# w_down kept unscaled and in one part; its scales on VectorE, the sum with x by accumulating DMAs and GpSimd

**Profile.** How to read it: one execution, slowest core, us unless ns; L and a number is a source line. 1 busy time by engine, 2 the same in 40 slices (tenths; PEclk the granted TensorE clock), 3 DMA queues, 4 the chain that set the end, 5 groups by cost and what they waited for, 6 DMA issues and landing times.

```text
span 91.9 us, 1733 instructions
## 1 busy us (share of the span) xinstructions
PE 76.6 (83%) x549; PEld 37.5 (41%) x556; DVE 75.4 (82%) x163; ACT 68.8 (75%) x127; POOL 59.2 (64%) x59
## 2 busy tenths in 40 slices
PE   3998589779785899999999999999969779897830
PEld 1432131143223363636546363644636446442310
DVE  2068979889698879999998999999899999798840
ACT  6187333895998998998999899899978898833300
POOL 2002975859999997987979798797979353420000
PEclk9999999999999999999999999999999999999998
DMA  1999999999000003032030303113030320300372
GB/s 34 259 334 350 366 408 398 387 386 359 30 0 0 0 4 118 7 114 87 27 114 0 114 4 121 76 38 114 0 114 0 121 93 21 114 4 0 118 279 74
DMA packets 6490, 11.92 MB, mean 130 GB/s; under 512 B 752, under 2 KB 1264, under 8 KB 6480
## 3 DMA queue, kind: packets, MB, share of 16 engines
q1 hardware_dynamic: 6480, 11.79, 36.0%
HBM read 7.59 MB, written 4.19 MB: 128 GB/s over the span
## 4 chain that ended last, share of the span: by engine, by line
PE 46%; DVE 22%; POOL 9%; issue 9%; DMA 5%; ACT 3%; POOLq 1%; SPq 0%; DVEq 0%
PE bank L710 14%; PE bank L753 13%; PE bank L771 9%; DMA mix<-mix_stack 5%; PE bank L724 4%; POOL xs L373 4%; DVE amax L613 4%; DVE mix L532 3%; DVE amax L504 3%; POOL xs L371 2%; PE bank L734 2%; DVE bank L509 2%; DVE glu L499 2%; PE bank L804 2%; DVE res L521 2%
## 5 line engine op out<-in xcount | busy, mean ns | idle before, releaser
L373 POOL TENSOR_TENSOR xs<-y,row_sb 128x1024 f32<-128x1024 bf16 x14 | 30.5, 2182 | 1.0 <-ACT y L407 1.0
L753 PE MATMUL bank<-wd,qiT 128*128 128x512 bf16 x83 | 21.5, 388 | 3.1 <-ACT qiT L436 2.1
L410 ACT ACTIVATE xs<-xs,rscales 128x512 f32<-128x512 f32 x32 | 21.4, 722 | 1.6 <-DVE rscales L495 1.6
L710 PE MATMUL bank<-x_sb,blocks 32*32 32x512 f32 (+1 forms) x136 | 19.0, 650 | 0.4 <-DVE blocks L563 0.4
L771 PE MATMUL bank<-wgu,qT 128*128 128x256 bf16 x128 | 17.1, 275 | 1.9 <-ACT qT L453 1.1
L613 DVE TENSOR_REDUCE amax<-xs 128x2 f32<-128x1024 f32 x14 | 16.9, 1208 | 0.0
L349 POOL TENSOR_TENSOR glu<-glu,row_sb 128x256 f32<-128x256 f32 x15 | 10.9, 727 | 7.6 <-ACT glu L431 7.6
L771 PEld LDWEIGHTS bank<-wgu,qT 128*128 128x128 bf16 x128 | 12.0, 96 | 8.8 <-ACT qT L453 2.9
L753 PEld LDWEIGHTS bank<-wd,qiT 128*128 128x128 bf16 x90 | 7.6, 96 | 18.0 <-ACT qiT L436 10.3
L453 ACT ACTIVATE qT<-bank 128x1024 bf16<-128x1024 f16 x14 | 14.2, 1015 | 0.0
L354 POOL TENSOR_TENSOR xi<-inter,row_sb 128x256 f32<-128x256 bf16 x15 | 10.1, 676 | 4.3 <-DVE inter L514 4.3
(11 more groups left out here) (70 smaller groups left out, 73.5 us busy)
## 6 DMA issues: line engine op xcount, KB each, us to landing
x_sb<-x SPq DMA_DIRECT2D x16, 256.0 KB, 9.4
out<-res SPq DMA_DIRECT2D x15, 256.0 KB, 2.0
wgu<-w_gate_up SPq DMA_DIRECT2D x2, 512.0 KB, 7.2
wd<-w_down SPq DMA_DIRECT2D x1, 512.0 KB, 5.1
row_sb<-rows SPq DMA_DIRECT2D x1, 512.0 KB, 7.2
mix<-mix_stack SPq DMA_DIRECT2D x1, 396.0 KB, 4.2
row_sb<-rows SPq DMA_DIRECT2D x1, 384.0 KB, 8.9
row_sb<-rows SPq DMA_DIRECT2D x1, 256.0 KB, 5.2
```

What stands on the lines that cost most here:

```text
L373: nc.gpsimd.tensor_tensor(xs[:, c % XS_BUFS], y[:, c % Y_BUFS, :].unsqueeze(1).broadcast_to((P, 2, H)), inv_gu, ALU.mult).then_inc(xs_done, 1)
L410: nc.scalar.activation(xs[:, c % XS_BUFS, half, :], xs[:, c % XS_BUFS, half, :], ACT.Copy, bias=ROUND_MAGIC, scale=gu_scale(rscales, c, ha ...
L710: last = nc.tensor.matmul(mixed[quarter, :], blocks[quarter, 0:C, c], x_sb[quarter, c, cut], start=True, stop=True)
L753: last = nc.tensor.matmul(down_bank(c), qiT[:, c % 2, i, :], top_half(wd[:, n, i]), start=(n == 0 and i == 0), stop=(n == PARTS - 1 and i ...
```

**Old kernel.**

| | before |
|---|---|
| time, median of 3 | 93.29 us |
| the profiled execution: time, span | 93.7 us, 91.9 us |
| busy: TensorE, VectorE, ScalarE, GpSimd | 83%, 82%, 75%, 64% |
| TensorE, w_down, L753 (x83 recorded) | 388 ns each |
| GpSimd for a tile: L373, L349, L354 | 2182, 727, 676 ns |
| VectorE, sum with x, L521 | 744 ns |
| store of a tile, 256 KB: issue to landing, median | 2.0 us |

**Computes.**

```python
# x (64, 32, 512), cond (64, 128); all f32 unless said
att   = softmax(mlp(cond))                          # (64, 8)
agg_w = einsum('bk,koi->boi', att, weight)          # a 32x32 mix for each batch
agg_b = att @ bias_k
y     = (einsum('boi,bih->boh', agg_w, x) + agg_b[:, :, None]).astype(bfloat16)

def dynamic_quant(v, inv):                          # per row
    vs = v.astype(float32) * inv
    scale = maximum(max(abs(vs), axis=-1) / 127, 1e-8)
    return clip(round(vs / scale), -127, 127), scale

qg, sg = dynamic_quant(y, inv_gate);  qu, su = dynamic_quant(y, inv_up)
gate = (qg @ w_gate.T) * sg * s_wgate               # w_gate, w_up: (256, 512)
up   = (qu @ w_up.T) * su * s_wup
inter = clip(silu(gate) * up, -10, 10).astype(bfloat16)
qi, si = dynamic_quant(inter, inv_inter)
out = x + (qi @ w_down.T) * si * s_wdown            # w_down: (512, 256), whole numbers
```

**Modification.** w_down is no longer multiplied by its scales nor split at the start. VectorE takes the maximum of its low halves, which joins the flag; w_down is split on GpSimd only if the flag is not zero. The flag then chooses one or three parts for w_down as well. VectorE's operation on each down product becomes `down * si * s_wdown`. For tiles 0 to 11, GpSimd's queue issues one accumulating DMA for each four tiles, which adds the products to x in SBUF, and one store of 1 MB follows each. For tiles 12 to 14 GpSimd makes the sum. For tile 15 VectorE scales and then adds, half by half.

```diff
-    XS_BUFS, Y_BUFS, RES_BUFS, XI_BUFS = 4, 4, 4, 3
+    XS_BUFS, Y_BUFS, XI_BUFS = 4, 4, 3
+    GROUP = 4
+    GROUPS = T // GROUP - 1
+    BY_DMA = GROUPS * GROUP
+    RES_BUFS = 2 * GROUP
...
         def _(sp):
-            for c in range(T - 1):
-                wait_tile(sp, res_done, c)
-                sp.dma_start(out_tiles[c], res[:, c % RES_BUFS, :]).then_inc(out_stored[c % RES_BUFS], 16)
+            for g in range(GROUPS):
+                tiles = slice(g * GROUP, (g + 1) * GROUP)
+                sp.wait_ge(x_added[g], 16)
+                sp.dma_start(out_tiles[tiles].rearrange("t p h -> p t h"), x_sb[:, tiles, :]).then_inc(out_stored, 16)
+            for c in range(BY_DMA, LAST):
+                sp.wait_ge(added, c - BY_DMA + 1)
+                sp.dma_start(out_tiles[c], x_sb[:, c, :]).then_inc(out_stored, 16)
...
         def _(pool):
-            pool.wait_ge(wd_in, 16)
-            pool.wait_ge(swd_in, 16)
-            for i in range(IC):
-                nc.gpsimd.tensor_tensor(wd[:, 0, i, :], wd[:, 0, i, :], swd, ALU.mult).then_inc(wd_scaled, 1)
-            pool.wait_ge(wd_scaled, 1)
-            split_wd(nc.gpsimd, 1, 0).then_inc(wd_split_pool, 1)
-            pool.wait_ge(wd_split_dve, 1)
-            split_wd(nc.gpsimd, 2, 1).then_inc(wd_split_pool, 1)
...
+            def add_group(g):
+                tiles = slice(g * GROUP, (g + 1) * GROUP)
+                first = g * GROUP % RES_BUFS
+                wait_tile(pool, res_done, (g + 1) * GROUP - 1)
+                pool.dma_start(x_sb[:, tiles, :], res[:, first:first + GROUP, :], accum_op=ALU.add).then_inc(x_added[g], 16)
...
+                done = s - LAG["res"]
+                if 0 < done and done % GROUP == 0:
+                    add_group(done // GROUP - 1)
             weigh_silu(LAST - 1)
             smooth_inter(LAST - 1)
+            add_group(GROUPS - 1)
+            for c in range(BY_DMA, LAST):
+                wait_tile(pool, res_done, c)
+                nc.gpsimd.tensor_tensor(x_sb[:, c, :], x_sb[:, c, :], res[:, c % RES_BUFS, :], ALU.add).then_inc(added, 1)
...
-            def add_x(c):
+            def scale_down(c):
                 wait_tile(dve, down_done, c)
-                if c >= RES_BUFS:
-                    dve.wait_ge(out_stored[c % RES_BUFS], 16 * (c // RES_BUFS))
+                if c >= RES_BUFS and c % GROUP == 0:
+                    dve.wait_ge(x_added[c // GROUP - RES_BUFS // GROUP], 16)
                 nc.vector.scalar_tensor_tensor(out=res[:, c % RES_BUFS, :], in0=down_bank(c), scalar=inter_scale(scales, c),
-                                               in1=x_sb[:, c, :], op0=ALU.mult, op1=ALU.add).then_inc(res_done, 1)
+                                               in1=swd, op0=ALU.mult, op1=ALU.mult).then_inc(res_done, 1)
...
-            dve.wait_ge(wd_scaled, 2)
-            split_wd(nc.vector, 1, 1).then_inc(wd_split_dve, 1)
+            dve.wait_ge(wd_in, 16)
+            for i in range(IC):
+                nc.vector.tensor_reduce(low_sum[:, WGU_LOADS + i:WGU_LOADS + i + 1], wd_low_halves(i), AX_X, ALU.max).then_inc(wd_low_done, 1)
...
-            dve.wait_ge(wd_split_pool, 1)
-            split_wd(nc.vector, 2, 0).then_inc(wd_split_dve, 1)
+            dve.wait_ge(swd_in, 16)
...
             for n, half in enumerate(LAST_HALVES):
                 dve.wait_ge(last_down_done, n + 1)
-                nc.vector.scalar_tensor_tensor(out=res[:, b, half], in0=last_down_ps[n][:, half], scalar=inter_scale(scales, T - 1),
-                                               in1=x_sb[:, T - 1, half], op0=ALU.mult, op1=ALU.add).then_inc(last_res_done, 1)
+                scaled = last_down_ps[n][:, half]
+                nc.vector.scalar_tensor_tensor(out=scaled, in0=scaled, scalar=inter_scale(scales, LAST), in1=swd[:, half],
+                                               op0=ALU.mult, op1=ALU.mult).then_inc(last_scaled, 1)
+                dve.wait_ge(last_scaled, n + 1)
+                nc.vector.scalar_tensor_tensor(out=x_sb[:, LAST, half], in0=scaled, scalar=1.0, in1=x_sb[:, LAST, half],
+                                               op0=ALU.mult, op1=ALU.add).then_inc(last_res_done, 1)
...
-            def down(c, between=None):
+            def down(c, parts, between=None):
...
-                for n in range(PARTS):
+                for n in range(parts):
                     for i in range(IC):
```

More of the change, by code:

```diff
@@ L110, in adaln_ffn_kernel @@
         blocks = sb("blocks", [P, C + 1, QUAD])
-        low_sum = sb("low_sum", [P, WGU_LOADS])
+        LOW_SUMS = WGU_LOADS + IC
+        low_sum = sb("low_sum", [P, LOW_SUMS])
         split_flag = sb("split_flag", [1, 1], I32)
@@ L192, in adaln_ffn_kernel @@
         wgu_split = sem("wgu_split")
[L193 to L197, removed]
+        wd_split = sem("wd_split")
+        wd_low_done = sem("wd_low_done")
+        x_added = [sem(f"x_added_{g}") for g in range(GROUPS)]
+        out_stored = sem("out_stored")
+        added = sem("added")
         mix_done = sem("mix_done")
@@ L227, in adaln_ffn_kernel @@
         last_down_done = sem("last_down_done")
+        last_scaled = sem("last_scaled")
         last_res_done = sem("last_res_done")
@@ L264, in weigh @@
             return nc.vector.scalar_tensor_tensor(out=product, in0=value, scalar=1.0, in1=weights, op0=ALU.mult, op1=ALU.mult)
[L266 to L271, removed]
         def bias_of(c):
@@ L278, in low_halves, with wd_low_halves @@
             return flat.rearrange("p (n two) -> p n two", two=2)[:, :, 0]
+        def wd_low_halves(i):
+            return wd[:, 0, i, :].bitcast(U16).rearrange("p (n two) -> p n two", two=2)[:, :, 0]
         block = ctx.enter_context(nc.Block())
@@ L306, in _ @@
                 load_x(t)
-            for c in range(T - 1):
-                wait_tile(sp, res_done, c)
-                sp.dma_start(out_tiles[c], res[:, c % RES_BUFS, :]).then_inc(out_stored[c % RES_BUFS], 16)
+            for g in range(GROUPS):
[5 more added lines that the diff above has]
+                sp.dma_start(out_tiles[c], x_sb[:, c, :]).then_inc(out_stored, 16)
             for n, half in enumerate(LAST_HALVES):
                 sp.wait_ge(last_res_done, n + 1)
-                sp.dma_start(out_tiles[T - 1][:, half], res[:, (T - 1) % RES_BUFS, half]).then_inc(last_stored, 16)
-            for b in range(RES_BUFS):
-                sp.wait_ge(out_stored[b], 16 * len(range(b, T - 1, RES_BUFS)))
+                sp.dma_start(out_tiles[LAST][:, half], x_sb[:, LAST, half]).then_inc(last_stored, 16)
+            sp.wait_ge(out_stored, 16 * (GROUPS + LAST - BY_DMA))
             sp.wait_ge(last_stored, 16 * len(LAST_HALVES))
@@ L344, in split_wgu @@
                         nc.gpsimd.tensor_tensor(rest, whole, top_half(whole), ALU.subtract).then_inc(wgu_split, 1)
+                    for part in range(1, PARTS):
+                        if part > 1:
+                            pool.wait_ge(wd_split, part - 1)
+                        whole, rest = (wd[:, n].rearrange("p c n -> p (c n)") for n in (part - 1, part))
+                        nc.gpsimd.tensor_tensor(rest, whole, top_half(whole), ALU.subtract).then_inc(wd_split, 1)
                 pool.end_ifs()
@@ L623, in _ @@
                 if has(s, "res"):
-                    add_x(s - LAG["res"])
+                    scale_down(s - LAG["res"])
             gate(LAST - 1)
@@ L651, in _ @@
             for c in range(LAST - 3, LAST):
-                add_x(c)
-            b = (T - 1) % RES_BUFS
-            dve.wait_ge(out_stored[b], 16 * ((T - 1) // RES_BUFS))
+                scale_down(c)
             for n, half in enumerate(LAST_HALVES):
                 dve.wait_ge(last_down_done, n + 1)
-                nc.vector.scalar_tensor_tensor(out=res[:, b, half], in0=last_down_ps[n][:, half], scalar=inter_scale(scales, T - 1),
-                                               in1=x_sb[:, T - 1, half], op0=ALU.mult, op1=ALU.add).then_inc(last_res_done, 1)
+                scaled = last_down_ps[n][:, half]
[4 more added lines that the diff above has]
+                                               op0=ALU.mult, op1=ALU.add).then_inc(last_res_done, 1)
         @block.tensor
@@ L735, in turn_inter @@
                 last.then_inc(tri_done, 1)
-            def down(c, between=None):
+            def down(c, parts, between=None):
                 wait_tile(pe, qiT_done, c)
-                if c == 0:
-                    pe.wait_ge(wd_split_pool, 2)
-                    pe.wait_ge(wd_split_dve, 2)
+                if c == 0 and parts > 1:
+                    pe.wait_ge(wd_split, PARTS - 1)
                 if c < LAST - 2:
@@ L748, in down @@
                     pe.wait_ge(qT_up_done, UP_HALVES)
-                for n in range(PARTS):
+                for n in range(parts):
                     for i in range(IC):
-                        if between and (n, i) == (PARTS - 1, IC - 1):
+                        if between and (n, i) == (parts - 1, IC - 1):
```

(15 more changed lines are left out.)

**After the run.** Change in run time: +4.1%.

The changed kernel takes 97.38 us (96.82 to 98.27), against 93.29 us before: a ratio of 1.0408, 95% interval 1.0308 to 1.0508. It is slower by 4.1 us, and outside the predicted range. A median is of all executions of a kernel; a ratio leaves out the slow ones, more than 1.5% above the kernel's fastest.

A forecast was written before the change was run, and what follows sets the result against it. VectorE was to replace TensorE as the full pipeline's limit, with GpSimd's late sums setting the tail: -1.8 + 1.7 us and a little off for overlap gave 93.1 us, range 91.7 to 95.6.

The forecast's parts named there:

- the accumulating DMA would hide behind GpSimd's sums: Kernel's end: if the third accumulating DMA's adding is quick, its path hides behind GpSimd's late sums; nothing charged.
- The bound of 8 us: Third accumulating DMA, kernel's end: only if adding 1 MB takes 8 us or more does it end the kernel.
- strongest way to slower: Kernel's end: third accumulating DMA issued about 80 us, 2 MB of stores start near 89, end about 95.5 us.
- The gain: Full pipeline: VectorE becomes the limit at about 3.85 us a tile; 0.2 us on some nine tiles, about 1.8 us.
- counted nothing: First tiles: the splitting of w_down goes, but GpSimd's smoothing sets them, so no gain was counted.
- The tail: Kernel's end: GpSimd's three sums, 1.497 us for each, end at 90.2 us, 1.7 us after the old last sum.
- either way: Kernel's end: a store of 256 KB lands in 2.0 us, before and after the change.
- The last tile's two operations: VectorE's last half costs about 1 us more, last matmuls about 1 us less; stays under GpSimd's sums.

**Why the prediction was wrong.**

**The main cause.** The change is slower because its third accumulating DMA lands too late: its 1 MB result, and the stores queued behind it, can only go out when all computing is over. It was issued at 78.79 us and took 7.6 us; its store was issued at 86.41, and 2 MB of output followed, at some 370 GB/s, until about 93 us. With that DMA alone issued earlier, ahead of GpSimd's last two products, the kernel took 93.68 us in place of 97.38. Without it (x left out of four tiles, their products stored directly) it took 93.52. So it costs 3.7 to 3.9 us. With all three made plain copies, it landed in 4.7 us and the kernel took 94.79 us, in a single execution.

**The other half of the account.** With the DMA issued earlier the change is level with before (ratio 1.0011, interval 0.9979 to 1.0044). w_down in one part, with sum and stores as before and the column scales left out, took 90.19 us against 93.45, a gain of 3.3 us. GpSimd's sums of the three late tiles took 2.6 us of that back: with the third DMA left out, the kernel took 90.93 us without them and 93.52 with them. The remaining 0.7 us is not resolved.

**The step that failed: the accumulating DMA would hide behind GpSimd's sums.** The forecast put nothing on the third DMA: only an adding of 8 us or more was to cost something, and a quicker one was to hide behind GpSimd's sums of the late tiles. The DMA took 7.6 us and landed at 86.4 us, level with the sums' end at 86.34, and still cost 3.7 us. What has to be hidden is not the landing but the stores that follow: its own 1 MB, 2.8 us of writing at 370 GB/s, and the late tiles' stores, which stand behind it in SyncE's order. The bound of 8 us does not follow from the prediction's own figures either. They gave the 2 MB of stores 95.5 - 89 = 6.5 us and let the way over the sums end at 90.2 + 2.0 = 92.2 us, so a landing after 85.7 us would have shown: 5.7 us of adding after an issue at 80. Issued earlier, the DMA landed as the sums began, and its cost was gone. How the loss divides between the late megabyte and the order of the stores was not tried.

On the landing time the Trainium skill, page "DMA: Bandwidth & Descriptors", section "Anatomy of one DMA — SWDGE (gpsimd) path", gives a fit of 2.0 us plus the bytes at 436 GB/s; an estimate from that page for 1 MB is 4.4 us. The trace of the plain copy agrees (4.7 us). The accumulating DMA's 7.6 us does not, and the measurement decides.

**The price of a late DMA: the right end by luck, and on the wrong clock.** The prediction named a late third DMA as the strongest way to slower, with its stores starting near 89 us and the end at 95.5 us. The span did end at 95.5 us, but two sizes were off by 2.6 us each and cancelled: the stores started at 86.41 us, and from there to the end it took 9.1 us in place of 6.5. Besides, 95.5 us is on the trace's clock. The execution's time was 97.37 us, 1.9 us more, as before's was 93.7 us for a span of 91.9. The upper end of the range, 95.6, stands just above that span.

**The gain was undersized, and came by another engine.** The prediction said that TensorE would drop out as the limit and VectorE would hold a tile at 3.85 us, for about 1.8 us in all. TensorE did drop out. But the trace reads as if ScalarE, which the prediction did not weigh, took its place: a tile takes 3.87 us in the full pipeline, ScalarE is busy for 37.26 of the 38 us from 28 to 66 us and waits for nothing from 30 to 66, while VectorE (35.82 us busy) steps every 3.82 us and then waits. No run tried a faster ScalarE or VectorE. That 3.87 lies so near to 3.85 is luck. The gain was 3.2 us by the start of VectorE's late scalings (85.01 to 81.82). GpSimd makes 14 smoothings of a full tile; from the start of the first to the start of the last it took 68.36 - 19.77 = 48.59 us before and 65.42 - 18.98 = 46.44 us after, which is 2.15 us less. Another 0.8 us came ahead of them, for which the prediction counted nothing. Where that comes from is not shown: in the profiles of the five other kernels run, all with w_down in one part, the first full smoothing began at anything from 18.27 to 20.03 us.

**The tail was undersized as well, and one term of it had the wrong reason.** The prediction took 1.5 us for each of GpSimd's three sums and had the last end 1.7 us later than the old last sum. They took 3.71 us together, about 1.24 us each. Counted from the first late operation on VectorE they ended after 86.34 - 81.82 = 4.5 us, where before's last sum ended after 88.58 - 85.01 = 3.6 us: 0.9 us later. They cost 2.6 us all the same. The prediction let a tile's store land in 2.0 us "either way". But with the sums three tiles and two halves go out at the very end: with the third DMA left out, SyncE's last wait for stores was 3.3 us with the sums and 1.8 us without them.

**What held.** The last tile's two operations on VectorE lie within the 0.7 us that is not resolved. And GpSimd's issue of the first two accumulating DMAs did not break the pace of the tiles: from the first to the last full smoothing the changed kernel took 46.44 us, and the kernel with w_down in one part alone, without such DMAs, 65.25 - 18.96 = 46.29 us.

**What to carry to other kernels.**

A DMA that finishes a result in SBUF is hidden only if the store behind it is hidden too: count back from the end of the last computation through the store, the landing and the issue, and put the issue there in the queue's program, not where the loop happens to end. Grouping tiles into one large DMA was cheap here in the middle of the pipeline and dear at its end, where it turned stores that would have been spread over the last tiles into one block. When a change takes work from the busiest engine, look at every engine that is close behind it, not only at the one that the change touches. And keep one clock through a sum: an end read from a trace is on the span's clock, and is compared with the span before, not with an execution's time.

**What the runs showed of the hardware.**

- An accumulating DMA within SBUF moved its bytes at about half the rate of a copy: 197 against 373 GB/s, with the DMA engines' share at 0.99 in both, and 7.6 against 4.7 us from issue to landing for 1 MB.
- Behind the issue of an accumulating DMA GpSimd's next three operations are longer than behind that of a plain copy. GpSimd's timeline around the first issue, of the changed kernel and then of the run with copies in place of the accumulating DMAs:

```profile
48.63 0.99 POOL L364 DMA_DIRECT2D x_sb<-res  x1
49.37 1.01 POOL L353 TENSOR_TENSOR glu<-glu,row_sb 128x256 f32<-128x256 f32 x1
50.06 2.42 POOL L383 TENSOR_TENSOR xs<-y,row_sb 128x1024 f32<-128x1024 bf16 x1
52.17 0.93 POOL L358 TENSOR_TENSOR xi<-inter,row_sb 128x256 f32<-128x256 bf16 x1
```

```profile
49.09 0.72 POOL L364 DMA_DIRECT2D x_sb<-res  x1
49.83 0.74 POOL L353 TENSOR_TENSOR glu<-glu,row_sb 128x256 f32<-128x256 f32 x1
50.52 2.15 POOL L383 TENSOR_TENSOR xs<-y,row_sb 128x1024 f32<-128x1024 bf16 x1
52.63 0.66 POOL L358 TENSOR_TENSOR xi<-inter,row_sb 128x256 f32<-128x256 bf16 x1
```

  Each of the three operations behind the issue is 0.27 us longer with the accumulating DMA. Why was not tried.
- Taking away GpSimd's multiplication of w_down (8.69 to 11.64 us) sped VectorE up at the start. VectorE's last subtraction on the mixing weights, both of whose operands are in SBUF, took 1.73 us beside that multiplication and 0.69 us without it (before, and then after):

```profile
8.77 1.73 DVE L532 TENSOR_TENSOR mix<-mix 32x528 f32<-32x528 f32 x1
```

```profile
8.53 0.69 DVE L550 TENSOR_TENSOR mix<-mix 32x528 f32<-32x528 f32 x1
```

  The Trainium skill, page "SBUF — State Buffer", section "Who interferes with whom", says that a VectorE instruction with two SBUF inputs contends with a GpSimd instruction that reads SBUF; these two rows agree.
- TensorE's granted clock went from 1.00 to 0.50 (1.2 GHz) in the tail of the changed kernel. The engine had been busy for 0.32 us of the 2 us from 78 to 80, and the clock's mean was 0.74 from 82 to 84. It fell earlier with one part alone (busy for 0.08 us of the same 2 us, mean 0.56 from 80 to 82), and with the copies (0.49 us, 0.52), so these busy times do not put the falls in order. Before, the engine was busy for 1.60 us of those 2 us, and the clock stayed at 1.00 until 90 us. The fall cost the kernel with one part alone nothing that shows: its tail from the first late operation on VectorE, 88.5 - 81.56 = 6.9 us, is as long as before's.
